# One of seven products of the gate and up weights done as seven quarter products, with the casts of the input moved ahead in the front

## The diff under test

It has two parts. In every gate/up pair but the first, the P4 products of both units (A22 of up and of gate, each 128x1024, by T4, 1024x512) are taken together as one product of a 2x2 block matrix with a 2x2 block matrix, and this is again done as seven products, each of four matmuls of 128x128 by 128x256. The sums of weights that they need (`quarter_sums`, 128x512 each) are made by GpSimd; the sums of activations (`xq`) are made there once. In the front the casts of x go ahead of DVE's waits for PE's small products, pass B starts at k = 11 rather than 7, several small products move behind the last slice of x, and the order of the statistics changes. There are two buffers of raw weights in place of three. The core of the diff:

```diff
-NR = 3
+NR = 2
-LAG = 7
+BK = 11
...
+            g.wait_ge(xt_done, 4)
+            g.tensor_sub(xq_all("t1"), xq_all("t3"), xq_all("b11")).then_inc(xq_done, 1)
+            g.wait_ge(xq_done, 1)
+            g.tensor_sub(xq_all("t3"), xq_all("b22"), xq_all("t3")).then_inc(xq_done, 1)
+            g.tensor_sub(xq_all("t2"), xq_all("b22"), xq_all("t1")).then_inc(xq_done, 1)
...
+            def quarter_sums(n, p):
+                g.wait_ge(conv, 2 * (n + 2))
+                g.wait_ge(s_done, 4 * (n + 1))
+                g.wait_ge(p6_mm, n + 1)
+                g.tensor_add(wq_all(n, "s1"), wq_all(n, "a21"), wq_all(n, "a22")).then_inc(wq_done, 1)
+                g.wait_ge(wq_done, 4 * p + 1)
+                g.tensor_sub(wq_all(n, "s2"), wq_all(n, "s1"), wq_all(n, "a11")).then_inc(wq_done, 1)
+                g.wait_ge(p5_mm, n + 1)
+                g.tensor_sub(wq_all(n, "s3"), wq_all(n, "a11"), wq_all(n, "a21")).then_inc(wq_done, 1)
+                g.wait_ge(wq_done, 4 * p + 2)
+                g.tensor_sub(wq_all(n, "s4"), wq_all(n, "a12"), wq_all(n, "s2")).then_inc(wq_done, 1)
...
             for n in range(NU - 3):
                 gr, what, c = unit(n)
+                if what == 0:
+                    quarter_sums(n, quart(n))
...
# PE, front: order of the small products
-                if k == 1:
+                if k == 3:
                     wcm_mean()
-                if k == 5:
+                if k == 7:
                     wdv_mean()
-                if k >= LAG:
-                    pass_b(k - LAG)
+                if k >= BK:
+                    pass_b(2 * (k - BK))
+                    pass_b(2 * (k - BK) + 1)
...
# PE, up unit, behind P1
+                if what == 1:
+                    t.wait_ge(u2q_done, pq + 1)
+                    for k in range(4):
+                        t.matmul(E[:, 0:Q], wq(n - 1, "a12", k), xqk("b21", k), ...)
+                    for k in range(4):
+                        mm = t.matmul(E[:, Q:H], wq(n - 1, "a22", k), xqk("t4", k), ...)
+                    mm.then_inc(q24_mm, 1)
...
# PE, up unit, behind P5
+                if what == 1:
+                    t.wait_ge(u3_done, n + 1)
+                    t.wait_ge(wq_done, 4 * (pq + 1))
+                    for k in range(4):
+                        t.matmul(BD[:, 0:Q], wq(n - 1, "s3", k), xqk("t3", k), ...)
+                    for k in range(4):
+                        mm = t.matmul(BD[:, Q:H], wq(n - 1, "s1", k), xqk("t1", k), ...)
+                    mm.then_inc(q75_mm, 1)
...
# PE, behind P2 (P4 itself stays in down units alone)
+                if what == 0:
+                    t.wait_ge(u3_done, n + 1)
+                    t.wait_ge(wq_done, 4 * pq + 2)
+                    if n == 0:
+                        t.wait_ge(xq_done, 4)
+                    for k in range(4):
+                        t.matmul(BD[:, Q:H], wq(n, "s2", k), xqk("t2", k), ...)
+                    for k in range(4):
+                        mm = t.matmul(BD[:, 0:Q], wq(n, "a11", k), xqk("b11", k), ...)
+                    mm.then_inc(q16_mm, 1)
...
# PE, up unit, behind P3
+                if what == 1:
+                    t.wait_ge(q5_rd, pq + 1)
+                    for k in range(4):
+                        mm = t.matmul(BD[:, Q:H], wq(n - 1, "s4", k), xqk("b22", k), ...)
+                    mm.then_inc(q3_mm, 1)
...
# DVE, front
-            cast(0)
-            cast(1)
+            for k in range(4):
+                cast(k)
             v.wait_ge(wcm_in, 16)
             stack_sum(wcm_f, wcm_sum)
-            cast(2)
+            cast(4)
...
             stack_sum(wcm_f, wdv_sum)
-            cast(5)
+            cast(7)
+            cast(8)
+            cast(9)
             v.wait_ge(dsum_mm, 1)
...
-            for k in range(6, KC):
+            for k in range(10, KC):
                 cast(k)
-                if k == 13:
-                    v.wait_ge(m_mm, 1)
...
# DVE, up unit, behind c22 and h_tile(B22)
+                    v.wait_ge(q24_mm, pq + 1)
+                    v.tensor_add(tsq(n, P1, 0), E[:, 0:Q], tsq(n, U3, 0)).then_inc(q_done, 1)
+                    v.tensor_add(tsq(n, U3, 1), tsq(n - 1, C11, 0), tsq(n, U3, 1)).then_inc(q_done, 1)
+                    v.wait_ge(q75_mm, pq + 1)
+                    v.tensor_add(tsq(n - 1, C11, 1), BD[:, 0:Q], tsq(n - 1, C11, 0)).then_inc(q_done, 1)
+                    v.wait_ge(q_done, 4 * pq + 3)
+                    v.tensor_add(y, ... 128x512 ...).then_inc(q_done, 1)
+                    v.wait_ge(q_done, 4 * pq + 4)
+                    v.tensor_add(sgq(2, 1), BD[:, Q:H], tsq(n - 1, U3, 1)).then_inc(q5_rd, 1)
+                    v.tensor_add(sgq(2, 0), E[:, Q:H], tsq(n - 1, U3, 0)).then_inc(c21_done, 1)
```

More of the change, by code:

```diff
@@ L16 @@
 H = 512
+Q = 256
 KC = 16
@@ L123, in build_nc @@
     rcol = sb("rcol", [128, 3 * 8], BF16)
-    t3x = sb("t3x", [128, T], BF16)
+    with nc.sbuf_tensor("t3x", [128, T], BF16) as t3x:
+        pass
+    xq = sb("xq", [128, 3 * 4 * Q], F16)
     t3w = sb("t3w", [65, D], BF16)
@@ L226, in build_nc @@
     std_silu = sem("std_silu")
+    xq_done = sem("xq_done")
+    wq_done = sem("wq_done")
+    q16_mm = sem("q16_mm")
+    q24_mm = sem("q24_mm")
+    q75_mm = sem("q75_mm")
+    q3_mm = sem("q3_mm")
+    q1_cp = sem("q1_cp")
+    u2q_done = sem("u2q_done")
+    q5_rd = sem("q5_rd")
+    q_done = sem("q_done")
     p1_mm = sem("p1_mm")
@@ L328, in ts, with quart, wq, wq_all @@
         return ts_sb[n % 2][:, i * H:(i + 1) * H]
+    def quart(n):
+        gr, what, j = unit(n)
+        return NP * gr + j - 1 if what < 2 and n >= 0 else None
+    def wq(n, name, k):
+        if name in ("a11", "a12"):
+            return wk(n + 1, A22, k + (4 if name == "a12" else 0))
+        if name == "a22":
+            return wk(n, A22, 4 + k)
+        i = ("s1", "s2", "s3", "s4").index(name)
+        return wk(n, (S2, S1)[i // 2], 4 * (i % 2) + k)
+    def wq_all(n, name):
+        lo = {"a11": 0, "a12": H, "a21": 0, "a22": H}.get(name)
+        if lo is not None:
+            return wblk(n + 1 if name in ("a11", "a12") else n, A22)[:, lo:lo + H]
+        i = ("s1", "s2", "s3", "s4").index(name)
+        return wblk(n, (S2, S1)[i // 2])[:, (i % 2) * H:(i % 2 + 1) * H]
+    QB = {"b11": (0, 0), "t3": (0, Q), "b21": (4, 0), "b22": (4, Q)}
+    QT = {"t1": 0, "t2": 1, "t4": 2}
+    def xqk(name, k):
+        if name in QB:
+            k0, lo = QB[name]
+            o = ((T4 - T1) * NP + k0 + k) * H + lo
+            return xt[:, o:o + Q]
+        o = (QT[name] * 4 + k) * Q
+        return xq[:, o:o + Q]
+    def xq_all(name):
+        if name in QB:
+            k0, lo = QB[name]
+            return xall(T4)[:, k0:k0 + 4, lo:lo + Q]
+        o = QT[name] * 4 * Q
+        return xq[:, o:o + 4 * Q].rearrange("p (k s) -> p k s", s=Q)
+    def tsq(n, i, hh):
+        return ts_sb[n % 2][:, i * H + hh * Q:i * H + (hh + 1) * Q]
+    def sgq(i, hh):
+        return sg_sb[:, i * H + hh * Q:i * H + (hh + 1) * Q]
     def sg(i):
@@ L340, in _ @@
                             u_v[:, per * q:per * (q + 1), :]).then_inc(x_in[q], 16)
-                if q == 0:
+                if q == 1:
                     y.dma_start(wcm_f[:, :], wcmt_d[:, :]).then_inc(wcm_in, 16)
@@ L354, in _ @@
                 y.dma_start(raw_sb[u % NR][:, :], w_d[u, :, :]).then_inc(raw_in[u % NR], 16)
-                ci = res_chunk(u - 6)
+                ci = res_chunk(u - 5)
                 if ci is not None and ci > 0:
@@ L416, in _ @@
             g.dma_start(t3w[64:65, :], dvr_d[:, :]).then_inc(t3w_in, 16)
-            g.wait_ge(qt_mm, 1)
-            g.memset(wt_sb[:, :], 0.0).then_inc(wt_zero, 1)
             g.wait_ge(raw_in[0], 16)
             for b in range(4):
+                if b == 2:
+                    g.wait_ge(qt_mm, 1)
+                    g.memset(wt_sb[:, :], 0.0).then_inc(wt_zero, 1)
                 g.tensor_scalar_add(wblk(-2, b), raw_sb[0][:, b * WB:(b + 1) * WB],
                                     -128.0).then_inc(conv0[0], 1)
+            g.wait_ge(xt_done, 4)
[3 more added lines that the diff above has]
+            g.tensor_sub(xq_all("t2"), xq_all("b22"), xq_all("t1")).then_inc(xq_done, 1)
+            g.wait_ge(xq_done, 3)
+            g.tensor_sub(xq_all("t4"), xq_all("b21"), xq_all("t2")).then_inc(xq_done, 1)
+            def quarter_sums(n, p):
[9 more added lines that the diff above has]
+                g.tensor_sub(wq_all(n, "s4"), wq_all(n, "a12"), wq_all(n, "s2")).then_inc(wq_done, 1)
             g.wait_ge(x1_st, 16 * KC)
@@ L491, in state_t @@
                 t.wait_ge(bfly, 24)
+                t.wait_ge(t3c_cp, 2)
                 t.matmul(PS[:, H:H + 64], q0_sb[:, 0:128], ident[0:64, 0:64],
@@ L531, in _ @@
                 mm.then_inc(c_mm, 1)
-                if k == 1:
+                if k == 3:
                     wcm_mean()
-                if k == 5:
+                if k == 7:
                     wdv_mean()
-                if k == 7:
```

(194 more changed lines are left out.)

8 lines of the change are left out of this document (removed).

## The computation

```python
x = u                                         # 1 x 8192 x 2048, f32
z = layernorm(x)
state = butterfly(z @ W_b_rank @ W_b_state)   # 8 levels of 2x2 factors
x = x + (x + (state @ W_c_rank @ W_c_model + D_vec * z) - x)   # x plus the mixer's output
z = layernorm(x)
g = z @ ((gate_w - 128) * gate_scale).T       # 8192 x 8192, weights 0..255
v = z @ ((up_w - 128) * up_scale).T
h = silu(g) * v
x = x + h @ ((down_w - 128) * down_scale).T
```

## The kernel as it stood

| what | value |
|---|---|
| time, median of 3 runs | 1263.04 us |
| time of the profiled execution | 1264.05 us |
| its span, slowest core | 1261.5 us |
| PE busy | 1231.8 us (98%) |
| DVE busy | 812.5 us (64%) |
| ACT busy | 639.7 us (51%) |
| POOL (GpSimd) busy | 107.1 us (8%) |
| PE's share of the chain that ended last | 96% |
| busy from 119 to 300 us, of 181.00 us: PE, DVE | 181.00, 136.00 us |

### Its profile

One profiled execution on the slowest core, in us unless ns is written; L12 is line 12 of the kernel. 1 busy time (PEld: TensorE's weight loads), 2 busy tenths in 40 slices (PEclk: granted clock), 3 DMA queues, 4 the chain that ended last, 5 costly groups with the idle time before them and its releaser, 6 DMA issues.

```text
span 1261.5 us, 17409 instructions; the slowest of 8 cores (1257.5 to 1261.5 us)
## 1 busy us (share of the span) xinstructions
PE 1231.8 (98%) x5710; PEld 553.6 (44%) x5710; DVE 812.5 (64%) x1306; ACT 639.7 (51%) x587; POOL 107.1 (8%) x121
## 2 busy tenths in 40 slices
PE   4899999999999999999999999999999999999998
PEld 1344444444444444444444444444444444444443
DVE  5497777775546777776455776676545677566454
ACT  3366535445564544545566354444655535545561
POOL 7400000001110000000111000000111000000111
PEclk8899999999999999999999999999999999999999
DMA  8922333243776334233677211111767111111665
GB/s 279 326 62 67 83 102 82 69 101 74 144 120 147 84 69 105 78 84 69 132 137 135 63 38 47 51 34 51 122 130 141 42 50 51 35 51 34 130 118 103
DMA packets 33766, 121.14 MB, mean 96 GB/s; under 512 B 3936, under 2 KB 4144, under 8 KB 33680
## 3 DMA queue, kind: packets, MB, share of 16 engines
q0 software_dynamic: 11472, 41.24, 22.3%
q1 hardware_dynamic: 21760, 78.65, 18.8%
q10 hardware_dynamic: 448, 0.15, 0.0%
HBM read 69.97 MB, written 50.33 MB: 95 GB/s over the span
## 4 chain that ended last, share of the span: by engine, by line
PE 96%; DMA 1%; DVE 1%; issue 1%; SPq 0%; ACT 0%; DVEq 0%; ACTq 0%
PE bank L716 13%; PE bank L722 13%; PE bank L680 13%; PE bank L696 13%; PE bank L687 13%; PE bank L692 13%; PE bank L665 13%; PE bank L624 2%; DMA x_sb<-u_in 1%; PE bank L508 1%; PE bank L529 1%; PE bank L708 1%; PE bank L614 1%; PE bank L616 1%; PE bank L523 1%
## 5 line engine op out<-in xcount | busy, mean ns | idle before, releaser
L793 ACT ACTIVATE w<-raw,n 128x2048 f16<-128x2048 uint8 x188 | 366.4, 2000 | 0.0
L817 ACT COPY ts<-bank 128x512 f32<-128x512 f32 x94 | 55.2, 587 | 260.8 <-PE bank L665 259.5
L1136 DVE TENSOR_TENSOR ts<-bank,ts 128x512 f32<-128x512 f32 x93 | 64.3, 692 | 160.9 <-PE bank L680 160.9
L716 PE MATMUL bank<-xt,w 128*128 128x512 f16 x496 | 117.2, 379 | 0.0
L722 PE MATMUL bank<-xh,w 128*128 128x512 f16 x496 | 117.2, 379 | 0.0
L687 PE MATMUL bank<-xh,w 128*128 128x512 f16 x496 | 117.2, 379 | 0.0
L692 PE MATMUL bank<-xt,w 128*128 128x512 f16 x496 | 117.2, 379 | 0.0
L680 PE MATMUL bank<-xt,w 128*128 128x512 f16 x496 | 117.2, 379 | 0.0
L696 PE MATMUL bank<-xh,w 128*128 128x512 f16 x496 | 117.2, 379 | 0.0
L665 PE MATMUL bank<-xh,w 128*128 128x512 f16 x496 | 117.2, 379 | 0.0
L1143 DVE TENSOR_TENSOR ts<-bank,ts 128x512 f32<-128x512 f32 x93 | 64.3, 692 | 40.9 <-PE bank L687 40.9
(11 more groups left out here) (197 smaller groups left out, 1645.5 us busy)
## 6 DMA issues: line engine op xcount, KB each, us to landing
raw<-w_d SPq DMA_DIRECT2D x96, 512.0 KB, 4.0
out_d<-ts POOLq DMA_DIRECT2D x62, 512.0 KB, 7.6
x_sb<-u_in SPq DMA_DIRECT2D x8, 1024.0 KB, 21.2
out_d<-x_sb SPq DMA_DIRECT2D x16, 512.0 KB, 18.7
xs<-u_in SPq DMA_DIRECT2D x16, 512.0 KB, 4.6
out_d<-xs POOLq DMA_DIRECT2D x16, 512.0 KB, 5.5
sg_sb<-out_d SPq DMA_DIRECT2D x2, 512.0 KB, 11.5
out_d<-sg_sb SPq DMA_DIRECT2D x4, 256.0 KB, 3.1
```

Source lines behind the costliest of these rows:

```text
L716: mm = t.matmul(BD, wk(n, A22, k), mv(T4, k), start=False, stop=(k == NP - 1), skip_group_check=True)
L793: s.activation(w_sb[(n + 2) % NW][:, b * WB:(b + 2) * WB], raw_sb[(n + 2) % NR][:, b * WB:(b + 2) * WB], AF.Identity, bias=n128[:, :]).the ...
L817: s.copy(ts(n, P1), BA).then_inc(p1_cp, 1)
L1136: v.tensor_add(ts(n, U2), BB, ts(n, P1)).then_inc(u2_done, 1)
```

## On the chip

The kernel now needs 3.2% more time.

The changed kernel is slower: its undisturbed executions took 1302.24 and 1303.71 us, against a median of 1262.94 us, a ratio of 1.0319 (95% interval 1.0302 to 1.0336), 40 us more.

What follows compares the result with a forecast made beforehand. The prediction took PE to bound the kernel (96% of the chain that ended last). Terms: 13.4 from the pairs + 6 from the front - 3 allowed, about 16 us less: 1247 us, 1238 to 1260 in 8 of 10.

Steps and rivals of the forecast that it cites:

- PE saves 0.43 us per pair by 28 matmuls of 256 columns in place of 16 of 512: Each pair's P4 products on PE: 3.02 us instead of 3.46, 13.4 us over 31 pairs, one microsecond allowed for less.
- GpSimd's first two sums take about 3 us of the 5.5 that they have: GpSimd, per pair: two 512-column weight sums at about 1.5 us each, within P7, P5, P2 and the residual's products.
- hidden, with margin for interference: GpSimd's weight sums in each pair: about 3 us within 5.5, so they were given no cost.
- DVE frees the bank of the last quarter product before P3 ends, in 3.9 of 4.3 us: Up unit: DVE's seven operations take some 3.9 us between the ends of P5 and P3; called close, 1 us counted in all.
- One microsecond for the first pair: First gate/up pair: it waits for the `xq` sums, counted as 1 us lost.
- The casts moved ahead in the front give 6 us: Front: PE waits 10.9 us for casts and 2.4 for first statistics; x loads and later pass B leave 6 us gain.
- strongest rival: Each pair: GpSimd, sharing memory access with DVE, takes 7 us, PE stalls 1.5; about 1290 us. Chance of slower overall: 0.14.

## Looking back

### Why the prediction was wrong

The forecast was 1247 us, 16 us less; the time came out 40 us above the kernel before. The main cause is that GpSimd's four sums of weights per pair hold DVE, which comes late out of the up unit as it is, so that PE stops twice in each of 27 gate units, for 1.4 to 1.8 us together; with the same sums done by DVE the kernel took 1257.06 us. The step that failed is the one that put these sums at nothing. Point by point:

- **PE saves 0.43 us per pair by 28 matmuls of 256 columns in place of 16 of 512: right.** Four of them take 0.43 to 0.44 us. In the changed kernel with GpSimd's sums cut to 8 columns, where PE is not stopped, a pair without the residual's products takes 23.80 us against 24.17 before, 0.37 us less.
- **GpSimd's first two sums take about 3 us of the 5.5 that they have: right, and not what mattered.** They took 1.19 and 1.41 us in the mean, and PE never waited for them.
- **GpSimd's sums "hidden, with margin for interference": this step failed, and it is the main cause.** It looked for what DVE does to GpSimd. What counted is what GpSimd does to DVE: DVE operations with both inputs in SBUF that meet a sum of GpSimd took 1.63, 1.36, 1.13 and 1.04 us for 0.68, 0.75, 0.42 and 0.68, about 2.5 us per pair. Each ended 0.28 (the one of 0.42 us) or 0.55 us behind the end of the sum that it met, so nearly all of its work came after it; an addition from PSUM and one SBUF tile ran in its 0.68 us in the midst of a sum. With GpSimd's sums cut to 8 columns the kernel took 1255.2 us, and with the same sums done by DVE 1257.06 us: the placement of the sums on GpSimd costs 46 us of the 1303. The Trainium skill, SBUF — State Buffer, section Who interferes with whom, states that a VectorE instruction with two SBUF inputs contends with a GpSimd instruction that reads SBUF. The same page of the Trainium skill, section Summary: rules for kernel authors, states that then the second one to issue fully blocks until the first finishes. The trace agrees with both, by the 0.28 and 0.55 us and by the addition from PSUM that kept its 0.68 us. By this rule the stretch could have been priced beforehand.
- **DVE frees the bank of the last quarter product before P3 ends, in 3.9 of 4.3 us: right, with little to spare.** In one pair of the trace DVE took 4.2 us, from 843.30 to 847.51, and PE began that product at 847.66. But the reckoning stopped at the end of P3. Behind it DVE still has two tiles of h, a sum of weights, the last addition of the unit's products, three sums of h, a quarter addition, the tile B21 of h, which the change moves to the end, and the sum that needs it, and it enters the next gate unit late. This was not costed. It is the second condition: with DVE's six quarter additions cut to 8 columns, GpSimd's sums at full width and the operations as stretched as ever, the kernel took 1260.45 us, and outside the first pair PE lost at most 0.3 us in a pair. The changed kernel holds a test of its own: the three gate units that follow a down unit, out of which DVE comes in time, show no such wait. Here is DVE in one of them, which starts at 394.70 (L1281 is the sum of P1 and P6, L1288 adds P7 to it, L1183 and L1186 are sums of weights):

```profile
398.50 0.69 DVE L1281 TENSOR_TENSOR ts<-bank,ts 128x512 f32<-128x512 f32 x1 [2.83 <-PE bank L778]
399.10 1.42 DVE L1183 TENSOR_TENSOR w<-w 128x1024 f16<-128x1024 f16 x1
400.45 0.68 DVE L1288 TENSOR_TENSOR ts<-bank,ts 128x512 f32<-128x512 f32 x1
401.05 1.04 DVE L1186 TENSOR_TENSOR w<-w 128x1024 f16<-128x1024 f16 x1
```

  Its operations are stretched too, but the first addition began as soon as P6 was there, and the second was done at 401.13, long before PE needs its bank at 403.77.
- **One microsecond for the first pair: too small, again by the sums of weights.** It took 29.57 us for 24.61 before, 5 us more. DVE's four sums of h there took 2.07, 2.34, 1.37 and 1.19 us instead of 0.42: the first two ran beside GpSimd's `xq` sums (2.1 to 2.4 us each), the other two beside the sums of weights, which followed at once. With the sums of weights cut to 8 columns and the `xq` sums as they are, the pair took 25.75 us, 1.1 more than before.
- **The casts moved ahead in the front give 6 us: failed.** Over the eight cores the first P1 came at 111.7 us in the mean, at 111.9 before. The casts did come forward: in the mean of the cores the last one ended at 37.3 us, at 46.9 before, and pass A at 45.9, at 50.0 before. But PE's wait for casts fell from 10.9 only to 9.1 us, and pass B, which the change starts later, ended at 56.2 us, at 54.7 before. The statistics of the second layernorm need pass B, and the products that bring them to all partitions ended at 64.6 us in both kernels. PE's clock was lower as well: from 52 to 60 us the granted clock was 0.73 in the mean of the cores, 0.95 before, so part of this stretch ran at the lower of its two levels, 1.2 GHz. On the slowest core of the changed kernel (window, its length, PE and PEld busy, DVE, ACT, POOL, granted clock, DMA share, GB/s):

```profile
40.00:52.00 12.00, 11.72 (x62) 4.32 (x61) 2.19 (x3) 4.40 (x5) 3.66 (x3) 1.00 1.03 366
52.00:60.00 8.00, 7.42 (x49) 4.35 (x49) 3.75 (x19) 1.10 (x3) 5.54 (x3) 0.73 1.04 289
```

  That is read from the two traces; the front's part was not run alone, and how much of the 6 us each of the two took is open.

The account closes with the pitches of the traces: 13 pairs with the residual's products at 1.02 us more and 14 without at 1.46 make 33.7; the first pair 5.0; the three pairs behind down units 0.4 less each; and the first down unit of each group 0.56 more, 2.2. The sum is 39.7 us, and 40 were measured. In the first down unit of each group PE waits for a sum of h from DVE; this wait is the same with GpSimd's sums cut to 8 columns and with the sums on DVE, so it does not come from them. Without the stops the forecast would still have been 8 us too low: with GpSimd's sums cut to 8 columns the kernel took 1255.2 us, and what is missing to 1247 are the 6 us of the front and these 2.2 us, which the forecast had in no term.

The side that the forecast gave as its strongest rival, a GpSimd that needs twice the time and stops PE 1.5 us in each pair, had the size of the stop (1.4 to 1.8 us against a pair without stops) and the wrong road to it: GpSimd was not late, DVE was.

### What to carry to other kernels

Work given to an idle GpSimd isn't free for DVE: price each DVE operation that reads two SBUF tiles, in the stretch in which GpSimd will run, with up to the whole of a GpSimd instruction added to it (here 0.36 to 0.95 us beside sums of 1.15 to 1.60 us), and see whether DVE's results there have slack. A short sum of weights is better put on DVE itself (0.42 us here) than on GpSimd (1.15 to 1.60 us, and DVE held meanwhile). When an operation moves to the end of a stage, follow the engine into the next stage: that a bank is free before the last product ends says nothing about the work queued behind it.

### What the runs showed that was not expected

The pitch of a stopped pair is the same 25.63 us with and without the residual's products (0.43 us on PE): this fits a pace that DVE's sequence and GpSimd's sums set, so that PE's own work drops out of it. And the second sum of each two on GpSimd took longer (1.41 and 1.60 us in the mean) than the first (1.19 and 1.16), though all four are 512 columns wide. The trace bears on it: in all 31 pairs and on all cores the second sum begins while a DVE operation with two SBUF inputs is running, and ends 1.01 to 1.02 us behind the end of that operation. So DVE gets in between two sums of GpSimd, and the second of them waits in its turn. No run tried this alone.
